# Edge keys broadcast by DMA, two edge tables, and an opening whose two first units run sum by sum

## What was changed

The keys are no longer spread by TensorE. GpSimd writes them to DRAM once and four DMAs read 1536 keys each back onto all partitions (`fan_keys`); `find_same` reads them in SBUF. `fill_rows` takes two groups at a time. There are two tables instead of three. Layer 4 takes the tables up after its units 1, 3 and 5 instead of 2, 4 and 7. In the opening TensorE runs units 0 and 1 as single passes in crossed order and units 2 and 3 with the low weights last; the small transposes move behind unit 0's first two passes; ScalarE norms its second tile ahead of the third root, the transposes go tile by tile, and the weights of slots 1 to 3 are asked for once the third tile of x is in.

```diff
-    CHAINS = 3
+    CHAINS = 2
+    CHUNK = 3
+    U_PAIR = 2
...
-        TAKE_AT = (2, 4, 7)
+        TAKE_AT = (1, 3, 5)
...
             eng.wait_ge(x_in[0], 16)
-            for s in range(SLOTS):
+            load_turned(0, 0, 0)
+            eng.wait_ge(x_in[NT - 1], 16)
+            for s in range(1, SLOTS):
                 load_turned(0, s, s)
...
+            eng.dma_start(key_list[:].rearrange("(g p) -> g p", p=P), stage[:, 4 * P:5 * P]).then_inc(keys_out, 16)
...
+            def fan_keys(c):
+                keys = slice(c * CHUNK * BANK, (c + 1) * CHUNK * BANK)
+                eng.dma_start(key_rows[c], key_list[keys].partition_broadcast(P)).then_inc(keys_in[c], 16)
...
+            eng.wait_ge(keys_out, 16)
+            eng.wait_ge(t_up, KT)
+            fan_keys(0)
             eng.wait_ge(landed[1], 16 * QUADS)
             clear(0)
...
-            for c in range(1, CHAINS):
-                clear(c)
+            clear(1)
+            fan_keys(1)
             for g in range(G):
                 c, turn = g % CHAINS, g // CHAINS
-                eng.wait_ge(rows_up, g // GU + 1)
+                eng.wait_ge(rows_up, g // (U_PAIR * GU) + 1)
+                if g == U_PAIR:
+                    fan_keys(2)
+                if g == U_PAIR * GU:
+                    eng.wait_ge(keys_read, CHUNK * GU)
+                    fan_keys(3)
                 if turn:
                     eng.wait_ge(added[c], 16 * turn)
...
-            norms(0)
+            root(0)
+            root(1)
+            first_norm(0)
+            first_norm(1)
+            root(2)
             turn_hi(0, range(0, 3), a_t)
             hi_of_unit(0, 0)
-            eng.wait_ge(turned_small, 1)
...
             turn_hi(0, range(3, KT), a_t)
             hi_of_unit(1, 1)
+            eng.wait_ge(turned_small, 1)
...
                 if t == 1:
                     coefs(0, 0)
-            coefs(0, 1)
+                    coefs(0, 1)
             norm_tile(0, 2)
             flip(0, 0, 16 * QUADS)
-            turn_lo(0, range(0, 3), a_t)
-            lo_of_unit(0, 0)
-            turn_lo(0, range(3, 6), a_t)
+            turn_lo(0, range(0, 5), a_t)
             eng.wait_ge(t_lo, 5)
             flip(1, 1, 16 * QUADS)
-            turn_lo(0, range(6, KT), a_t)
+            turn_lo(0, range(5, KT), a_t)
+            lo_of_unit(0, 0)
             lo_of_unit(1, 1)
             flip(2, 2, 16 * QUADS)
...
             def find_same(u):
-                eng.wait_ge(keys_up, u + 1)
+                if u % CHUNK == 0:
+                    eng.wait_ge(keys_in[u // CHUNK], 16)
+                if u >= 2:
+                    eng.wait_ge(shares_up, u - 1)
                 for j in range(GU):
                     g = GU * u + j
-                    eng.scalar_tensor_tensor(same_key[:, u % 2, j, :], ps[:, 6 + u % 2, j * P:(j + 1) * P],
+                    m = u % CHUNK * BANK + j * P
+                    eng.scalar_tensor_tensor(same_key[:, u % 2, j, :], key_rows[u // CHUNK][:, m:m + P],
...
-                        if 2 <= u < U_DUPS + 2:
-                            fill_rows(u - 2)
+                        if 3 <= u < U_DUPS + 2 and u % U_PAIR:
+                            fill_rows(u - 3)
...
-            turn(0, range(0, 3), 0)
-            small()
-            turn(0, range(3, KT), 0)
-
-            def keys(u):
-                if u >= 2:
-                    eng.wait_ge(rows_up, u - 1)
-                for j in range(GU):
-                    g = GU * u + j
-                    tr = eng.transpose(ps[:, 6 + u % 2, j * P:(j + 1) * P],
-                                       idx[:, 4, g:g + 1].to_broadcast([P, P]), ident[:, :])
-                tr.then_inc(keys_up, 1)
+            turn(0, range(KT), 0)
...
+            def one_pass(u, act, weight):
+                acc, first, last = ps[:, 4 + u % 2, 0:N], act == 0 and weight == 0, weight == 1
+                eng.wait_ge(w_lo if weight else w_hi, u + 1)
+                if first and u >= 2:
+                    eng.wait_ge(acc_free, u - 1)
+                for k in range(KT):
+                    if u == 0 and not last:
+                        eng.wait_ge(t_lo if act else t_hi, k + 1)
+                    mm = eng.matmul(acc, ring(u % SLOTS, k)[weight], a_t[act][:, k, :], start=first and k == 0,
+                                    stop=last and k == KT - 1)
+                if last:
+                    mm.then_inc(w_used, 1)
+
+            def first_two():
+                one_pass(0, 0, 0)
+                one_pass(0, 1, 0)
+                small()
+                one_pass(1, 0, 0)
+                one_pass(0, 0, 1)
+                one_pass(1, 1, 0)
+                one_pass(1, 0, 1)
...
-                        turned_unit(L, u, u % SLOTS, u >= 2, u == 0)
+                        if u == 0:
+                            first_two()
+                        elif 2 <= u < 4:
+                            one_pass(u, 0, 0)
+                            one_pass(u, 1, 0)
+                            one_pass(u, 0, 1)
+                        elif u >= 4:
+                            turned_unit(L, u, u % SLOTS)
                         if 2 <= u < U_DUPS + 2:
                             shares_of(u - 2)
-                        if 1 <= u <= U_DUPS:
-                            keys(u - 1)
```

More of the change, by code:

```diff
@@ L93, in gnn_stack @@
         alike = sb("alike", [P, G])
-        last_of = sb("last_of", [P, GU])
-        moved = sb("moved", [P, GU])
+        last_of = sb("last_of", [P, U_PAIR * GU])
+        moved = sb("moved", [P, U_PAIR * GU])
         w_left = sb("w_left", [P, G])
@@ L128, in gnn_stack, with sums_of @@
         heads_out = [tmp[:, (2 * NT + j) * N:(2 * NT + j + 1) * N] for j in range(2)]
+        key_list = nc.dram_tensor("key_list", [E], F32, kind="Internal")
+        key_rows = [tmp[:, 0:CHUNK * BANK], tmp[:, CHUNK * BANK:2 * CHUNK * BANK], cells_own[:, 0:CHUNK * BANK],
+                    tmp[:, 0:CHUNK * BANK]]
+        assert U_DUPS == CHUNK * len(key_rows) and U_DUPS % U_PAIR == 0
+        def sums_of(u, units):
+            c = u % U_PAIR * 4 * GU
+            return ps[:, 6 + u // U_PAIR % 2, c:c + 4 * GU * units]
         code = [wedge[:, 2, P + j * G:P + (j + 1) * G] for j in range(2)]
@@ L242, in gnn_stack @@
         small_read = sem("small_read")
-        keys_up = sem("keys_up")
+        keys_out = sem("keys_out")
+        keys_in = [sem(f"keys_in{c}") for c in range(U_DUPS // CHUNK)]
         keys_read = sem("keys_read")
@@ L434, in _ @@
                               ALU.add).then_inc(ids_flat, 1)
+            eng.wait_ge(ids_flat, 1)
+            eng.dma_start(key_list[:].rearrange("(g p) -> g p", p=P), stage[:, 4 * P:5 * P]).then_inc(keys_out, 16)
             eng.wait_ge(blank_up, 1)
+            def fan_keys(c):
+                keys = slice(c * CHUNK * BANK, (c + 1) * CHUNK * BANK)
+                eng.dma_start(key_rows[c], key_list[keys].partition_broadcast(P)).then_inc(keys_in[c], 16)
             def clear(c):
@@ L527, in _ @@
                     link(eng.tensor_tensor(t2, t2, t3, ALU.add))
-                    if t == 0 and c == 1:
-                        read_table(2, 2)
                 link(eng.tensor_scalar(t3, cell[:, :, 1], 0.0, None, ALU.is_equal))
@@ L660, in _, with root, first_norm @@
             eng.dma_start(bias_rows[r:r + 1, 0:LASTM], b1[full:MID].rearrange("(a n) -> a n", a=1)).then_inc(bias_in, 16)
-            norms(0)
+            def root(t):
+                eng.wait_ge(var_up, t + 1)
+                eng.activation(rstd[:, t:t + 1], mv[:, t, 1:2], ACT.Sqrt, bias=eps[:, 0:1]).then_inc(std_up, 1)
+            def first_norm(t):
+                eng.wait_ge(coef_up, t + 1)
+                eng.activation(normed(0, t), x_cols(0, t), ACT.Identity, scale=rstd[:, t:t + 1],
+                               bias=nshift[:, t:t + 1]).then_inc(normed_act, 1)
+            root(0)
[3 more added lines that the diff above has]
+            root(2)
             turn_hi(0, range(0, 3), a_t)
             hi_of_unit(0, 0)
-            eng.wait_ge(turned_small, 1)
-            eng.activation(bias[:, :], ps[:, 4, 0:NB], ACT.Copy).then_inc(small_read, 1)
-            eng.activation(idx[:, :, :], ps[:, 4, P:P + 5 * G].rearrange("p (a g) -> p a g", a=5), ACT.Copy)\
-               .then_inc(small_read, 1)
             turn_hi(0, range(3, KT), a_t)
             hi_of_unit(1, 1)
+            eng.wait_ge(turned_small, 1)
+            eng.activation(bias[:, :], ps[:, 6, 0:NB], ACT.Copy).then_inc(small_read, 1)
+            eng.activation(idx[:, :, :], ps[:, 6, P:P + 5 * G].rearrange("p (a g) -> p a g", a=5), ACT.Copy)\
+               .then_inc(small_read, 1)
             eng.wait_ge(small_read, 2)
@@ L971, in fill_rows @@
             def fill_rows(u):
-                g4 = slice(GU * u, GU * (u + 1))
-                eng.wait_ge(keys_read, GU * (u + 1))
+                g4 = slice(GU * u, GU * (u + U_PAIR))
+                eng.wait_ge(keys_read, GU * (u + U_PAIR))
```

(45 more changed lines are left out.)

## What the kernel has to compute

```python
q = x @ wq.T + bq; q2 = (q @ wiq.T + biq)          # k and v likewise
mask = mask.at[src, dst].set(w[edge_type - 1])     # of equal (src, dst) the last edge counts
scores = einsum('hnd,hmd->hnm', q2, k2) * scale + mask[None]
deg = segment_sum(ones, dst)                       # blocks two and three: counts per (src, dst)
W = zeros.at[row, col].add(nnz_weight)             # block four: summed weight per (src, dst)
```

## The kernel as it stood

| | |
|---|---|
| time, median of 3 | 607.46 us (606.19 to 608.70) |
| the profiled execution: its own time, span in the trace | 607.16 us, 605.3 us |
| granted TensorE clock, mean | 0.998 |
| busy: TensorE, VectorE, ScalarE, GpSimd | 96%, 67%, 45%, 36% |
| busy from 30 to 45 us: TensorE, VectorE, ScalarE | 15.00, 14.79, 4.49 us |
| busy from 60 to 80 us: TensorE, VectorE, ScalarE | 20.00, 19.51, 6.96 us |
| share of DMA time in use, 20 to 45 us | above 1.0 |
| VectorE idle for the third tile of x, until 8.90 us | 1.54 us |
| ScalarE norms its second tile at | 10.74 us |
| first matmul of unit 0, of unit 1, of unit 2 | 17.11, 21.63, 26.26 us |
| GpSimd begins the mask of tile 0, after idling for VectorE | 172.85 us, 4.89 us |
| VectorE first reads a mask tile, last mask tile is written by | 222.10, 213.84 us |

### Profiler output for the unedited kernel

The page is one execution under the profiler, slowest core; times in us unless marked ns, Lnnn a source line. Parts: engine busy times, 40 slices in busy tenths (PEclk is TensorE's granted clock), DMA queues, the critical chain, the costliest instruction groups (busy, mean ns, idle before and its releaser), DMA issues.

```text
span 605.3 us, 9476 instructions
## 1 busy us (share of the span) xinstructions
PE 582.6 (96%) x3486; PEld 540.9 (89%) x3486; DVE 407.0 (67%) x758; ACT 271.5 (45%) x452; POOL 220.1 (36%) x253
## 2 busy tenths in 40 slices
PE   2999999999999999999999999999989999999996
PEld 1999999999999997778999999888779999888885
DVE  5999996776778668998878643433795333525455
ACT  4533325333354449998245555322364333424211
POOL 5958888875869934666001000000020000000013
PEclk9999999999999999999999999999999999999999
DMA  9997656679985792002546454534153334553002
GB/s 233 293 331 139 123 117 127 126 156 245 251 180 152 128 164 47 2 2 36 110 115 123 107 161 130 168 113 139 36 104 93 114 111 136 163 179 110 2 23 82
DMA packets 109228, 78.24 MB, mean 129 GB/s; under 512 B 46713, under 2 KB 101860, under 8 KB 109184
## 3 DMA queue, kind: packets, MB, share of 16 engines
q1 hardware_dynamic: 95872, 62.21, 38.7%
q0 software_dynamic: 13104, 15.42, 14.3%
q10 hardware_dynamic: 208, 0.03, 0.0%
HBM read 70.68 MB, written 6.96 MB: 128 GB/s over the span
## 4 chain that ended last, share of the span: by engine, by line
PE 82%; DVE 8%; ACT 5%; issue 2%; DMA 1%; SPq 0%; DVEq 0%; ACTq 0%
PE ps L1321 25%; PE ps L1322 25%; PE ps L1323 25%; ACT b_hi L720 2%; DVE b_lo L1025 2%; PE ps L1570 1%; PE ps L1585 1%; DMA x_sb<-in_x_dram 1%; DVE stats L895 1%; PE ps L1360 1%; PE ps L1640 1%; DVE x_sb L1201 1%; DVE ring_lo L891 1%; ACT tmp L713 1%; DVE b_lo L1192 1%
## 5 line engine op out<-in xcount | busy, mean ns | idle before, releaser
L1321 PE MATMUL ps<-a_hi,ring_hi 128*128 128x384 f32 (+1 forms) x352 | 118.6, 337 | 0.6 <-DVE a_lo L938 0.5
L1323 PE MATMUL ps<-a_lo,ring_hi 128*128 128x384 f32 (+1 forms) x352 | 117.8, 335 | 0.0
L1322 PE MATMUL ps<-a_hi,ring_lo 128*128 128x384 f32 (+1 forms) x352 | 117.7, 335 | 0.0
L889 DVE TENSOR_TENSOR ring_lo<-raw,ring_hi 128x1024 fp32r<-128x1024 f32 (+2 forms) x56 | 67.3, 1219 | 54.6 <-ACT ring_hi L595 54.5
L595 ACT ACTIVATE ring_hi<-raw 128x1024 fp32r<-128x1024 f32 (+2 forms) x56 | 57.5, 1047 | 57.7 <-PE ps L1323 57.7
L488 POOL DMA_INDIRECT cells<-rows,place x48 | 74.4, 1550 | 22.2 <-issue 11.8
L891 DVE TENSOR_TENSOR ring_lo<-ps,ring_hi 128x1024 fp32r<-128x1024 f32 x56 | 67.3, 1204 | 4.5 <-ACT ring_hi L600 4.4
L882 DVE STREAM_TRANSPOSE ps<-raw 128x1024 f32<-128x1024 f32 x56 | 70.0, 1251 | 0.5 <-DMA raw<-in_L_gnn_wq_dram 0.2
L1321 PEld LDWEIGHTS ps<-a_hi,ring_hi 128*128 128x128 f32 (+1 forms) x352 | 65.9, 187 | 1.2 <-issue 0.7
L1322 PE MATMUL ps<-ring_hi,d_act 128*128 128x512 f32 (+2 forms) x172 | 66.2, 385 | 0.0
L1322 PEld LDWEIGHTS ps<-a_hi,ring_lo 128*128 128x128 f32 (+1 forms) x352 | 65.9, 187 | 0.1
(11 more groups left out here) (253 smaller groups left out, 1281.1 us busy)
## 6 DMA issues: line engine op xcount, KB each, us to landing
raw<-in_L_gnn_W_dram SPq DMA_DIRECT2D x22, 512.0 KB, 3.7
raw<-in_L_gnn_W_self_dram SPq DMA_DIRECT2D x16, 512.0 KB, 4.4
raw<-in_L_gnn_W_neigh_dram SPq DMA_DIRECT2D x16, 512.0 KB, 4.2
cells<-d_act POOLq DMA_DIRECT2D x24, 192.0 KB, 6.6
raw<-in_L_gnn_wq_dram SPq DMA_DIRECT2D x32, 128.0 KB, 5.5
raw<-in_L_gnn_wiq_dram SPq DMA_DIRECT2D x32, 128.0 KB, 6.2
raw<-in_L_gnn_wk_dram SPq DMA_DIRECT2D x32, 128.0 KB, 2.7
raw<-in_L_gnn_wik_dram SPq DMA_DIRECT2D x32, 128.0 KB, 3.0
```

What stands on the lines that cost most here:

```text
L889: eng.tensor_tensor(d, r, as32(h), ALU.subtract).then_inc(w_lo, 1)
L1321: eng.matmul(out_, l[0], r[0], start=first, stop=False)
L1322: eng.matmul(out_, l[1], r[0], start=False, stop=False)
L1323: return eng.matmul(out_, l[0], r[1], start=False, stop=last)
```

## Measured

Run time went up by 1.1%.

| | before | after |
|---|---|---|
| time, median of 4 | 606.83 us | 613.91 us (611.38 to 615.87) |
| ratio, 95% interval | | 1.0109 (1.0086 to 1.0132) |
| profiled execution: own time, span | 607.16, 605.3 us | 611.38, 609.6 us |
| granted TensorE clock, mean | 0.998 | 0.993 |

The changed kernel is 1.1% slower, where 0.9% faster was forecast. Its profiled execution is the shortest of the four, so the trace shows 4.3 us of the 7.

A forecast was written before the change was run, and what follows sets the result against it. The prediction took TensorE to bound the touched stretch, 30 to 80 us. Sum: 607.5 - 5.3 (key transposes) + 0.4 (VectorE) - 0.6 (opening) = 602.0 us, range 599.5 to 605.3.

The forecast's parts named there:

- TensorE bounds the stretch: 30 to 80 us: TensorE has no gap; removing key transposes, 0.49 us in each of 12 units, saves 5.3 us.
- 0.4 us for VectorE: Same 12 units: VectorE at about 4.29 us is level with TensorE's 4.26, losing at most 0.4 us.
- The opening saves 0.6 us: Opening: VectorE starts 0.5 to 1 us sooner, small transposes (about 0.8 us) stand in TensorE's way; 0.6 us counted.
- fewer rivals: Opening: x landing with fewer rivals, with earlier norming of the second tile, starts VectorE's work 0.5 to 1 us sooner.
- Two tables raise the pitch of the additions: Indirect additions: each waits for the one two before; landing takes 3.9 us, pitch rises from 1.85 to about 2.1 us.
- an allowance of 0.3 us: Indirect additions: 0.3 us added to the 3.9 us landing in the forecast's pitch sum.
- They end near 140 us: Before layer 4: 48 additions from about 39 us end near 140; first tile back by about 151, wanted near 162.
- The mask: GpSimd's 41 us of mask work ends near 204 us, before it is needed at 216.
- The extra key traffic: Key broadcasts: 3 MB extra replaces the third table's clearing and reading, so none reaches the end.
- The way to end slower: Additions: landing counts after the 1.55 us issue; pitch 2.9 us, TensorE stands 26 us, about 628 us; any slowdown: chance 0.06.

## Afterwards

### Why the prediction was wrong

The forecast was 602.0 us (599.5 to 605.3); the time is 613.91 us, against 606.83 us before. **The main cause is that GpSimd's DMA queue delivers late twice: the edge tables for layer 4, which now go through two chains of additions instead of three, worth 4.5 us, and the key chunks for the early layers, which TensorE used to spread itself, worth 6.6 us.** With half of the additions left out the kernel took 609.39 us; with three of four key broadcasts left out as well, 602.75 us. The late tables make the kernel slower, and the late keys take the gain away; neither alone explains the result. The 6.6 us hold only with the tables out of the way: as long as they are late, most of what TensorE gains before them is waited away. With three tables, issuing the second chunk of keys earlier brought TensorE 3.47 us forward in the early layers and the kernel only 1.8 us (618.93 to 617.10 us).

- *TensorE bounds the stretch, and removing 12 groups of key transposes saves 5.3 us less 0.4 us for VectorE.* Right in mechanism, and nearly in size: with nothing late, 4.44 us were gained between units 0 and 13, where 5.3 - 0.4 = 4.9 were forecast. A unit took about 4.38 us ((79.40 - 44.40) / 8) instead of the predicted 4.26 to 4.29 us. In these 35.00 us TensorE was busy for 35.00 and VectorE for 34.23, so the two were level, as forecast.
- *The opening saves 0.6 us, because VectorE sets the start of unit 2.* Right in size as far as one profile of each kernel can tell. The third tile of x is taken up between 7.73 and 9.65 us in the changed kernel and its six variants, 8.90 us before, and unit 0's output follows: -1.53 us with x at 7.73, +0.01 us with x at 9.54. With x's own difference taken out, 0.3 to 0.7 us remain in all seven (for instance -1.53 + 1.17 = -0.36 and 0.01 - 0.64 = -0.63). One of the forecast's reasons is not shown: x was to come sooner with fewer rivals, but in three of the seven it was taken up later than before, at 9.46 to 9.65 us.
- *Two tables raise the pitch of the additions from 1.85 to about 2.1 us.* **This term failed in size.** It was half of the sum of the landing time and an allowance of 0.3 us. The chain shows 3.5 to 4.0 us to land and 0.82 us more until the next addition is issued, 4.3 to 4.8 us on a table. Over the 40 additions from 63.2 to 158.3 us the pitch was 2.38 us. With three tables most additions were 1.85 us apart again.
- *They end near 140 us, the first tile is back by about 151, wanted near 162.* **This is the step that failed.** The additions ended at 158.3 us, 18 us late: 11 us from the pitch (40 x 0.28), the other 7 from a slow start. The second addition waited 5.2 us for its table to be cleared, and the eighth was issued at 63.2 us, against 55.4 us before. From the last addition to the use of the first tile it took 16 us instead of 11, and the tile was used at 174.22 us, 23 us later than forecast. ScalarE and VectorE stood for it, 5.7 and 5.0 us, although TensorE was itself 1.47 us late. Asking for the tables one unit earlier sharpened it: at the old place, one unit of 4.2 us later, an estimated 0.8 to 1.5 us of these waits would have been left. This place was not tried.
- *The mask, 41 us of GpSimd work, ends near 204 us, before it is needed at 216.* It held nothing here, but only because the rest was late: the work took 39 us (182.9 to 221.9 us) and ended 5.3 us before its first read at 227.25 us, and 6 us after the 216 us at which it would have been wanted with the forecast gain.
- *The extra key traffic replaces the third table's clearing, so nothing of it reaches the end.* **Failed too.** The bytes balanced (GpSimd's queue moved 15.42 MB before and 15.05 MB after), but their order was not looked at. From 36 to 52 us the DMA share was above 1.0; the second chunk was issued behind 1.7 MB of clearing (nine strips of 192 KB), landed 12.8 us later, and VectorE lost 6.39 us. The forecast priced volume, where a deadline had to be met. Issued ahead of the clearing it landed in 9.3 us and came in time, but then VectorE stood 3.5 us for weights and 3.3 us for the fourth chunk, which goes out in the middle of the additions, and the time stayed at 613.94 us.
- *The way to end slower: landing counts from the end of the issue, so that the pitch is 2.9 us and the time 628 us.* The place was right, the mechanism not. A link of 4.3 to 4.8 us has no room for an issue of 1.55 us ahead of 3.9 us to land; what was too small is the gap after landing, 0.82 us instead of 0.3, and a smaller wait followed.

The Trainium skill, page "DMA: Bandwidth & Descriptors", section "Anatomy of one DMA — SWDGE (gpsimd) path", gives a GpSimd-issued DMA about 2.0 us plus its bytes over 436 GB/s, which makes an estimate of 3.8 us for a chunk of 768 KB. The trace has 7.0 to 12.8 us for the four chunks, with the DMA engines busy; the measurement decides.

What stays open: a kernel with all data in time and nothing left out was not built. Three tables with the second chunk first took 617.10 us, because the third tile, read in three dependent steps, was 10.6 us late for the earlier place in layer 4. With layer 4's old places this wait should be shorter; that was not tried.

### What to carry to other kernels

When work moves from a bounding engine to DMA, draw up two times for each transfer: when it can be issued behind what already stands in that queue, and when its reader wants it. Equal bytes are no proof of either. A chain of dependent DMAs costs landing plus the gap to the next issue, and its end is a floor in time: what the main engine gains before it is waited away. So price such a chain first, and move its consumer earlier only when the chain has ended earlier.

### What the runs showed of the hardware

- A dependent indirect addition of 128 rows was issued 0.82 us after the one before it had landed, with landing times of 3.49 and 3.96 us in the two links shown; the gap is about a fifth as long as the landing.
- Additions that mostly named the same 128 adjacent spare rows were 3.9 us apart instead of 2.4 us, with less other traffic in the queue. That the addresses are the cause is inferred from this pair of kernels; it was not tested by itself.
- The granted clock was at 0.52 in the 4 us after TensorE stopped near 42 us and at 0.62 in the next 4 us, in which it had begun again; from 52 us on it was full.
